# Transposed projections with parts stacked by on-chip DMAs, and head pairs in 64-row tiles, in a two-layer attention and mixture-of-experts kernel

**Profiler page.** The page is one execution under the profiler, slowest core; times in us unless marked ns, Lnnn a source line. Parts: engine busy times, 40 slices in busy tenths (PEclk is TensorE's granted clock), DMA queues, the critical chain, the costliest instruction groups (busy, mean ns, idle before and its releaser), DMA issues.

```text
span 414.7 us, 5656 instructions
## 1 busy us (share of the span) xinstructions
PE 337.5 (81%) x2020; PEld 175.8 (42%) x2020; DVE 317.8 (77%) x786; ACT 209.3 (50%) x343; POOL 103.2 (25%) x76
## 2 busy tenths in 40 slices
PE   2647889999999677647565699988999999999990
PEld 1545444577787643311352134352234344244540
DVE  6998786687978877974887978878878963259786
ACT  2323757342254367456133486787777877700400
POOL 5920001010110188879862106300000100000000
PEclk9996999999999988896859899999999999999997
DMA  7900000000000000000000000000000000000001
GB/s 235 396 5 1 2 0 2 1 2 0 2 1 2 0 2 0 2 0 2 0 2 0 0 2 1 2 2 0 2 1 2 0 0 2 0 2 0 0 1 51
DMA packets 1899, 7.46 MB, mean 18 GB/s; under 512 B 208, under 2 KB 336, under 8 KB 1488
## 3 DMA queue, kind: packets, MB, share of 16 engines
q1 hardware_dynamic: 1872, 7.11, 4.6%
HBM read 6.58 MB, written 0.52 MB: 17 GB/s over the span
## 4 chain that ended last, share of the span: by engine, by line
PE 51%; DVE 22%; ACT 11%; issue 9%; POOL 4%; DMA 1%; SPq 0%; POOLq 0%; DVEq 0%; ACTq 0%
PE scores_ps L580 19%; PE probs_ps L580 13%; PE out_ps L580 10%; DVE mx L1101 7%; ACT pT L892 5%; PE misc_ps L580 2%; PE scores_ps L675 2%; DVE Z L947 2%; PE scores_ps L665 2%; ACT kT L863 1%; DVE qT L1091 1%; DMA rows<-in_rows 1%; ACT qT L880 1%; DVE mcat L1116 1%; POOL rstd L513 1%
## 5 line engine op out<-in xcount | busy, mean ns | idle before, releaser
L892 ACT ACTIVATE pT<-probs_ps 128x512 f32<-128x512 f32 (+1 forms) x192 | 103.9, 593 | 40.3 <-PE probs_ps L580 38.4
L1101 DVE TENSOR_REDUCE mx<-scores_ps 128x2 f32<-128x1024 f32 (+1 forms) x96 | 100.4, 1076 | 22.6 <-PE scores_ps L580 22.3
L513 POOL TENSOR_TENSOR rstd<-var,consts 128x4 f32<-128x4 f32 x14 | 15.4, 1097 | 272.8 <-DVE var L969 143.6
L580 PE MATMUL probs_ps<-qT,kT 128*128 128x512 bf16 x128 | 42.8, 390 | 4.7 <-ACT pT L892 1.6
L543 POOL TENSOR_SCALAR pT<-pT 77x1024 f32<-77x1024 f32 x16 | 44.1, 2773 | 6.0 <-ACT pT L892 5.7
L580 PE MATMUL scores_ps<-XT,f 128*128 128x512 f32 x96 | 44.8, 596 | 0.7 <-ACT XT L824 0.7
L580 PE MATMUL scores_ps<-kT,qT 128*128 128x512 bf16 x128 | 37.6, 389 | 8.0 <-DVE mx L1101 5.7
L580 PE MATMUL out_ps<-pT,V 128*32 128x512 f32 x256 | 37.4, 604 | 0.0
L917 ACT ACTIVATE kT<-scores_ps 128x1024 f32<-128x1024 f32 x16 | 16.4, 1024 | 32.3 <-PE scores_ps L580 32.3
L580 PEld LDWEIGHTS probs_ps<-f0y,kT 128*128 128x128 f32 x256 | 30.5, 192 | 4.8 <-issue 4.0
L580 PE MATMUL probs_ps<-qT,kTc 128*77 128x512 bf16 x64 | 23.7, 436 | 9.7 <-ACT pT L892 5.0
(11 more groups left out here) (186 smaller groups left out, 504.3 us busy)
## 6 DMA issues: line engine op xcount, KB each, us to landing
f<-in_f SPq DMA_DIRECT2D x1, 1669.0 KB, 15.6
f<-in_f SPq DMA_DIRECT2D x1, 1028.0 KB, 8.7
f0y<-in_f0y SPq DMA_DIRECT2D x1, 1024.0 KB, 10.8
X<-in_x SPq DMA_DIRECT2D x2, 256.0 KB, 4.7
wb<-in_wb SPq DMA_DIRECT2D x1, 512.0 KB, 11.6
rows<-in_rows SPq DMA_DIRECT2D x1, 512.0 KB, 12.0
trig<-in_trig SPq DMA_DIRECT2D x1, 512.0 KB, 12.3
out<-ACC SPq DMA_DIRECT2D x2, 256.0 KB, 2.0
```

What stands on the lines that cost most here:

```text
L513: return pool.tensor_tensor(out, a, c, op)
L580: return nc.tensor.matmul(out, lhsT, rhs, start=start, stop=stop)
L892: nc.scalar.activation(pT[n % 2][0:parts_, 2 * half + k, :], probs_ps[probs.buf(step, k)][0:parts_, :], ACT.Exp, scale=SCALE[layer]).then_ ...
L1101: V_.tensor_reduce(dst, src, AX.X, ALU.max).then_inc(scores.read_sem(step), 1)
```

**Old kernel.**

| | us |
|---|---|
| median of 3 executions | 413.5 (413.04 to 415.81) |
| span of the profiled execution | 414.7 |
| PE busy | 337.5 (81%) |
| DVE busy | 317.8 (77%) |
| ACT busy | 209.3 (50%) |
| POOL busy | 103.2 (25%) |

**Task.**

```python
x = x + xattn0(layernorm(x), ctx)          # softmax(q k / sqrt(8)) v, then @ Wo + bo
n = layernorm(x)                            # router: top 2 of 8, softmax of the two
x = x + sum_e w[:, e] * (square(relu(n @ w1[e])) @ w2[e])        # hidden 256
d = layernorm(x)
x = x + layernorm(xattn1(d, ctx) + d) * gamma + beta    # no scale, NaN replaced by 0
n = layernorm(x)                            # self-attention over the 512 tokens
q, k, v = rope(n @ Wq), rope(n @ Wk_c @ Wk), n @ Wv_c @ Wv
y = rmsnorm(n + softmax(q k / sqrt(8)) v @ Wo) * norm1
h = silu(y @ a) * (y @ b)                   # one hidden for all 8 routed experts
y = y + shared(y) + sum_e w[:, e] * (h @ W2[e])         # gate: group, then top 2 in it
x = x + rmsnorm(y) * norm2
```

**Modification.** The ORDER text, the names of the PSUM buffers and most of the attention's data path are new.

- **Projections.** `QS` and `KP` compute q and k channel-major in one float32 matmul of 512 columns (two for the rotated ones, with a second, partner-swapped copy of the weights). ACT writes the high part with the bias; DVE the remainder, the middle and the low part, on whole 128x512 tiles. In layer 2 DVE does the rotation and all three parts. `VP` and `KVW` do the values and the product of the two low-rank weights.
- **Stacking.** Each head has 64 rows: six slots of 8 product rows, and two slots (6 and 7) for the maxima and for constants. `qT`, `kT`, `kTc` are filled from the part tiles by six DMAs from on-chip memory to on-chip memory for each projection, issued by SP, and the constant slots by `FILL`; a DMA `ZQ` clears a slot when layer 1 uses the other one.
- **64-row tiles.** `SMAX` and `ST` do two heads at once: two matmuls, one on rows 0 to 63 and one on rows 64 to 127, into the two banks of one buffer. One exponential of 1024 columns follows.
- **Maxima.** They are gathered for 8 pairs of heads at a time (layers 0 and 1) or 4 (layer 2): 8 `MCH`/`MTR` in all. ACT copies the transposed rows once, and one DMA puts them into `qT`.
- **Squares.** All 16 squares of the experts are on ACT.
- **PSUM.** `pairs_ps`, three buffers of two banks, serves SMAX, ST, FH, FY (now two experts a step), GH, SO, RO and the layer 2 projections in turn. `misc_ps` and `out_ps` stay. `pT` has three buffers instead of two.
- **Loads.** Five at the start from SP; the others from ACT, at places in ORDER.
- **Order.** The experts of batch 0 run together after the first attention but its last group; then the rest of batch 1's chain; then batch 1's experts mixed with layer 1's attention of batch 0; layer 1's attention of batch 1 is mixed with the self-attention of batch 0.

```diff
+CHUNK = (8, 8, 4)
+PT_BUFS = 3
+ACT_SQUARES = {("FH", b, e) for b in range(B) for e in range(E)}
+ACT_MAX_ROWS = {("MTR", l, b, c) for l in range(3) for b in range(B) for c in range(HP // CHUNK[l])}
+SUM_ON_POOL = False
 def psum_uses(step):
-    if kind == "SMAX":
-        return ["scores"]
-    if kind == "ST":
-        return ["probs"] * (HG // 2)
+    if kind in ("SMAX", "ST", "FH", "FY", "SO", "RO", "KP") or step[:2] == ("QS", 2):
+        return ["pairs"]
...
+            def slot(stack, s, width, first=0, n=HP):
+                return bass.AP(stack, s * HP * width + first * width, [[8 * HP * width, 16], [width, n], [1, width]])
+            def stack(to, planes, part_of, width, high, mid, low, landed):
+                for part, ready in enumerate((high, mid, low)):
+                    sp.wait_ge(*ready)
+                    for s, k in enumerate(part_of):
+                        if k == part:
+                            sp.dma_start(slot(to, s, width), planes[part][:, :]).then_inc(landed, 16)
+            def MTR(step, layer, b, c):
+                sp.wait_ge(*misc.read(step))
+                sp.dma_start(slot(qT[b], ROW_OF_MAX[layer], N, first, n), mpl[m % 2][0:16 * n, :]).then_inc(max_stacked[m % 2], 16)
...
-            def SMAX(step, layer, i, part, u):
+            def SMAX(step, layer, b, p, t):
-                for k in range(2):
-                        last = mm(ps[:, k, :], qT[b][:, pr, part * P:(part + 1) * P], kT[b][:, 2 * pr + k, :])
+                    for e in range(2):
+                        r = slice(64 * e, 64 * e + 64)
+                        last = mm(ps[:, e, :], qT[b][r, p, t * P:(t + 1) * P], kT[b][r, p, :])
...
-            def ST(step, layer, i, kt, half):
+            def ST(step, layer, b, p, kt):
-                    mm(out, keys, qT[b][:, h // 2, :]).then_inc(probs.full_sem(step, k), 1)
+                        last = mm(ps[:, e, :], kT[b][r, p, kt * P:(kt + 1) * P], qT[b][r, p, :])
...
             def FH(step, b, e):
+                    nc.scalar.activation(h2[n % 4][:, :, :].rearrange("p c n -> p (c n)"), relu[n % 2][:, :],
+                                         ACT.Square).then_inc(done["SQA"], 1)
...
+            def rotate(step, b, planes, high, high_turn):
+                tt(turned[b][:, :], ps[:, 0, :], cosT, ALU.mult)
+                tt(rest[b][:, :], ps[:, 1, :], sinT, ALU.mult).then_inc(pairs.read_sem(step), 1)
+                link(tt(turned[b][:, :], turned[b][:, :], rest[b][:, :], ALU.add))
+                V_.tensor_copy(planes[0][:, :], turned[b][:, :]).then_inc(high, 1)
+                link(tt(rest[b][:, :], turned[b][:, :], planes[0][:, :], ALU.subtract))
...
-            def split(cat, first, pairs, values, rest, part_of, parts=P):
+            def split(planes, r, mid_done, mid_turn, low_done):
-                for s, k in enumerate(part_of):
-                    if k < 2 and s != (s0, s1)[k]:
-                        V_.tensor_copy(dst(s), dst((s0, s1)[k]))
-                return tt(dst(s2), flat_heads(rest), dst(s1), ALU.subtract)
+                V_.tensor_copy(planes[1][:, :], r[:, :]).then_inc(mid_done, 1)
+                tt(planes[2][:, :], r[:, :], planes[1][:, :], ALU.subtract).then_inc(low_done, 1)
```

More of the change, by code:

```diff
@@ L41 @@
 HP = H // 2
-NGRP = B * GR
 VW = 32
@@ L255, with __init__ @@
 class Either:
-    def __init__(self, misc, scores):
-        self.of = lambda step: scores if step in BORROW else misc
+    def __init__(self, misc, pairs):
+        self.of = lambda step: pairs if step in BORROW else misc
     def reused(self, step):
@@ new lines, in squared @@
+        def squared(b, e):
+            kind = "SQA" if ("FH", b, e) in ACT_SQUARES else "SQD"
+            same = [s for s in schedule if s[0] == "FH" and (s in ACT_SQUARES) == (kind == "SQA")]
+            return done[kind], same.index(("FH", b, e)) + 1
+        hidden = [s for s in schedule if s[0] == "FH"]
+        fy_of = {s: ("FY", s[1], s[2] // 2) for s in hidden}
+        groups = [s[:4] for s in schedule if s[0] == "PV" and s[4] == 0]
+        turn_of_group = {s[1:]: n for n, s in enumerate(groups)}
@@ new lines, in KP, with QS @@
+            def KP(step, b):
+                if SUM_ON_POOL:
+                    rotation(step)
+            def QS(step, layer, b):
+                if SUM_ON_POOL and layer == 2:
+                    rotation(step)
+            parts = {"STAT": STAT, "NORM": NORM, "FIN1": FIN1, "QS": QS, "KP": KP, "ST": ST}
+            pool.memset(zeros[:, :].bitcast(U32), 0)
+            link(pool.memset(ones[:, :], 1.0))
+            pool.wait_ge(loaded["consts"], 16)
+            pool.tensor_scalar(ones[:, :], ones[:, :], col["three"], None, ALU.mult).then_inc(planes_set, 1)
@@ new lines, in ST, with PV @@
+                last.then_inc(pairs.full_sem(step), 1)
+            def PV(step, layer, b, g, kt):
+                n = prob_turn[layer, b, g, kt]
+                m = turn_of_group[layer, b, g]
+                if kt == 0 and g == 0:
+                    if layer == 1:
+                        pe.wait_ge(done["CV"], B)
+                    else:
+                        pe.wait_ge(*misc.read(("VP", b) if layer else ("CKV", 0)))
+                if kt == 0 and m:
+                    pe.wait_ge(*out_read(groups[m - 1]))
+                rows_ = P if layer == 2 else C
@@ new lines, in CKV @@
+                dve.wait_ge(*after("CMID", layer))
+                tt(lo[:, :], r[:, :], mid[:, :], ALU.subtract).then_inc(done["CLO"], 1)
+                dve.wait_ge(loaded["rows" if layer else "rows0"], 16)
+                dve.wait_ge(zeroed, ZERO["Vc"])
+                bv = row[f"bv{layer}"][0:C, :].rearrange("p (h d) -> p h d", d=DH)
+                src = ps[0:C, B * CP:B * CP + B * P].rearrange("p (b h d) -> p b h d", b=B, d=DH)
+                for b in range(B):
+                    last = tt(Vc[layer][b][0:C, :, 0:DH], src[:, b, :, :], bv, ALU.add)
```

1184 lines of the change are left out of this document (567 added, 617 removed).

**After the run.** New time over old: 0.930, so faster.

The changed kernel takes 386.2 us in the median of four executions (382.6 to 391.6), the kernel before 414.3 (413.0 to 415.8): a ratio of 0.930, with an interval of 0.924 to 0.937. A repeat of the same kernel gave 382.8 us (381.9 to 383.2) and 0.923 (0.918 to 0.928). The forecast was 366 us, in a range of 345 to 400.

What follows compares the result with a forecast made beforehand. PE paced the layer 0 experts and later self-attention, with chains between, neither PE nor DVE full throughout; new stage lengths summed to 367 us against a 414.7 span, 47.7 off, giving 366 us, range 345 to 400 (8 in 10).

Steps and rivals of the forecast that it cites:

- rivals 1 and 2: Row tiles not running at once, or every change of tiling mode draining PE: together 372 to 394 us, chance 0.20.
- Rival 1: Self-attention scores: 64-row tiles do not run at once, a group stays at 3.65 us; +14, 380 us; chance 0.20 shared.
- Rival 4: Stacks on the path land late, 11.6 us each instead of 3: 60 us more, 426 us; chance 0.08.
- Rival 2: Mixed experts mainly: every tiling mode change drains PE, 57 x 0.38 = 22 us, two thirds exposed; 381 us; chance 0.20 shared.
- Rivals 3 and 5: No stalls, 350 us, chance 0.13; or self-attention at 5 us a group, 160 for 117, 409 us, milder forms 0.13.
- The self-attention: With batch 1's layer 1: DVE 107 us sets pace over PE's 97, plus a tenth, 117; then 20 to last PV.
- Squares hidden in the experts of batch 0: Batch 0 experts: ReLU and square on ACT, 2.05 us an expert, hide under PE's 3.6 to 3.8; stage 29 us.
- the tail: After the last PV: as before 51.7 us, plus about 3 for a hidden and batch 0's routed outputs, 55.
- First exponential at 34: Start: first scores near 22, then about 12 us of maxima, split, transpose, copy and DMA; a gain of 2.
- First attention 24: First exponential to batch 0's experts: 24 us of ACT work, if fed throughout; experts at 58, gaining 11 in all.
- Chain 12: Batch 1's last group, transposes, output projection, layer norm and XT after batch 0's experts, uncovered by PE: some 12 us.
- Mixed stage and way to the self-attention 76: Batch 1 experts with batch 0's layer 1, from 99 to 141, then 34 us to first self-attention scores at 175.

**Why the prediction was right, and where it was off.**

**Direction, place and range: right; the sum was 17 to 20 us too low.** The measured time lies in the band that the prediction gave to rivals 1 and 2 (372 to 394); neither came, so that the range held is in part luck. The stretch from the end of batch 0's experts to the self-attention is where the time was won. With the transposes and slot copies gone and layer 1, batch 1, moved behind it, the self-attention starts at 199.3 (190.3 in the repeat) instead of 222. The 83 us there became 33.2 in the repeat, for the forecast's 34; the stages ahead of it ended at 157 us and not at 141. No run parts the share of the shorter data path from that of the new order.

**Rival 1 (row tiles not at once): refuted** by 0.19 against 0.28 us a matmul. **Rival 4 (late stacks): refuted as a price,** by the page's rows of after (median us to landing last):

```profile
qT<-qpl SPq DMA_DIRECT2D x36, 128.0 KB, 2.4
...
kT<-kpl SPq DMA_DIRECT2D x12, 128.0 KB, 2.4
```

2.4 where 3 was taken, and 10 would have turned the sign. The median hides two sets that were late beside loads of 1 MB, both in the start: the first query stacks (4.1 to 6.4 us in the repeat) and the first maxima (5.4). **Rival 2 (each change of mode drains): its price is refuted.** The Trainium skill, "TensorEngine Tiling (Array Packing)", section Tiling Modes, says that a change of mode drains TensorE. Putting the cross scores on full rows takes most changes out of the mixed stage, and it stayed at 80.4 us (79.9 in the repeat), where two thirds of 22 us would have gone. Full rows add 2.7 us of PE's time to the scores there, so a drain of a few us is not excluded. **Rivals 3 and 5** (no stalls, 350 us; a coupling that costs far more than a tenth, 409) did not come: the self-attention took 110 us for 117 with DVE idle 14% of it.

**The self-attention: right by two errors that cancel.** I took DVE for 107 us with a tenth of stalls; it was busy 94.4 of the 110 us from 199 to 309 (29.70 + 25.21 + 39.48) and idle 15.6. Behind the last maximum 20 us were counted and 26.7 came. PE and ACT are both near full there (26.02 and 25.17 of 27). The step left out a first hidden, a gate and the shared output, which stand there in PE's list, and counted 16 exponentials where 21 were left. In the repeat, PE, and the exponentials of after from 309 to 336:

```profile
308.37 1.06 PE L552 MATMUL misc_ps<-experts,XT 128*128 128x10 f32 x8
309.29 3.68 PE L552 MATMUL pairs_ps<-XT,experts 128*128 128x512 f32 x8
...
319.79 2.02 PE L552 MATMUL pairs_ps<-experts,hid 128*128 128x128 f32 x16
```

```profile
L836 ACT ACTIVATE pT<-pairs_ps 128x1024 f32<-128x1024 f32 x21 | 20.1, 1032 | 0.7 <-PE pairs_ps L552 0.6
```

On PE 1.06 + 3.68 + 2.02 = 6.8 us were missing, on ACT 5 exponentials (5.2) and what comes with the hidden's ReLU. Which of the two engines sets the pace there, no run shows.

**Squares hidden in the experts of batch 0: right** (29.0 us, PE full), and so is the tail (54.2 for 55).

**The steps that failed are terms of the sum that were too small,** 15 us in the repeat:

- *First exponential at 34*, +5.9: 3 of it the maxima's DMA beside a load, shown by moving the load. The other 3 (first scores at 25 and not 22) is the landing of the six query stacks. I had taken 3 us for all six, "as nothing else loads much then": ACT issues a load of 1 MB just then, and even alone six of them take 5.5 us from the first issue to the last landing, because SP issues them one after another, some 0.63 us each.
- *First attention 24*, +2.5 (+10.6 in the profiled execution): ACT was to pace it, with PE's durations at the upper level. At the lower level PE is full. Full rows bring back 24.4, without any other change. The gain of 11 us that was counted up to the experts came as 3 in the repeat and as a loss of 4 in the profiled execution.
- *Chain 12*, +3.0: 2.3 of it its matmuls at the lower level; at the upper level it takes 12.7.
- *Mixed stage and way to the self-attention 76*, +3.9 (79.5 to 84 in every kernel but the one with DVE's squares): the 34 us of the way took 33.2 in the repeat, and the 42 of the experts with layer 1, up to its last PV of batch 0, took 46.7. There PE's work is as counted, but its waits were put at nothing: it is busy 41.59 us and idle 5.1 (window of the repeat):

```profile
110.44:157.14 46.70, 41.59 (x284) 24.04 (x284) 25.64 (x84) 24.94 (x27) 23.19 (x10) 0.97 0.12 34
```

It waits most for DVE to empty `out_ps` (1.9), for the ReLU (1.6) and for the maxima's DMA (1.2); guard and changes of mode are not the reason. After's extra 3.2 us is two hidden steps at the lower level (3.4 more).

The prediction's windows already listed clocks of 0.77 to 0.83 where the kernel before waited. The durations for the new stages were taken from windows at 1.00, and no term asked at which level the new mix would run. That is the omission behind the second and third of these terms; behind the first and fourth stand waits that were counted too small or not at all.

**What to carry to other kernels.**

Before a duration from one stage is used for another, look at which of TensorE's two levels it was measured, and keep a second price, about twice, for a stage that will have waits and half-height tiles. Splitting the array in two can be worth nothing where the clock falls with it: test the same instructions on full rows before the layout is built. In a start where small on-chip DMAs stand on the path, move large loads behind them: one such load cost 3 us here. Price a set of DMAs by its issues in turn and its last landing, and look at the set that stands on the path and not at the median of all. Compare stretches by the work in them and not by the time on the clock, once an edit has moved that work.

**What was not expected of the hardware.**

- The lower level beside 64-row tiles: 0.52 granted in the first 36 us of the self-attention while PE was busy 30.48 us; with scores on 128 rows 0.94 while busy 29.41. Why, and why the level rises at different moments in the same code (about 48 to 73 us), no run here shows.
- The clock column said 1.00 from 38 to 73 us with eight matmuls at 1.93 us; durations are the safer sign.
- A cast of 0.43 us took 2.92 beside a fill on POOL (15.64 to 19.19), and ended 0.3 us behind it. The Trainium skill, "Trainium Architecture — The Big Picture", section What this means for kernel authors, calls the port pair that DVE and GpSimd share an exclusive lock; this cast agrees. The subtraction just ahead of it ran beside the same fill and took 0.75 us, as it does without the fill.
- On-chip DMAs of 128 KB landed in 2.3 to 2.5 us where no load ran beside them, and in up to 6.4 beside one of 1 MB; those of 64 KB in 2.0.
